# A two-layer attention kernel: the last batch in halves of positions, a reordered prologue, and another bank for theta of batch 1

### What is the reference?

```python
# layer 0, per batch: C = 256, CI = 128, N = 512
g, phi = conv(g_w, ctx).T, conv(phi_w, ctx)
theta  = conv(theta_w, x).T
y      = ((theta @ phi) / N @ g).T
x1     = batch_norm(conv(w_w, y)) + x
# layer 1, D = 32
q, k, v = conv(Wq, x1), conv(Wk, ctx), conv(Wv, ctx)
attn    = softmax(q.T @ k, axis=-1)
out     = v @ attn.T + x1
```

### What was edited?

It has three parts.

- The prologue: 9 warm-up products in place of 13; pack_b (the theta weights and the output weights) is loaded ahead of x of batch 0; ScalarE makes the high part of the theta weights, scales ww (with 1/N taken into the scale) and copies it out of PSUM, and VectorE makes the high part of x in its place; the four phi-g halves are saved ahead of three of the four low parts of v; mt of batch 0 has its own bank and waits for the phi-g halves alone; theta of batch 0 and the first projection of batch 1 take the product with the low part last; TensorE's order is ww, theta, mt, k, t1.
- Batch 1: its theta is written to pv_ps[0] in place of a bank of the ring, and waits for the projection of tile 2 to be saved in place of tile 0.
- The last batches: t1 and q of batch 15 come earlier among the products of batch 14, and eleven of those are left for the time of the last softmax, in place of nine, with 2 products on zeros in place of 8. The last batch's transposes, its products (256 columns in place of 512), its additions and its stores go by halves of the positions; ScalarE normalises rows 2 and 3 in place of VectorE.

```diff
+WARM_UP, KEEP_WARM = 9, 2
...
+        def theta_bank(a):
+            return pv_ps[0] if is_second(a) else bank("theta")
+        def mt_bank(a):
+            return s_ps[1] if is_at_most(a, 0) else bank("mt")
...
+        HALF = N // 2
+        half_pt_ps = [[ring_ps[0], ring_ps[1]], [s_ps[0], s_ps[1]]]
+        half_pv_ps = [[pv_ps[0], pv_ps[1]], [s_ps[2], s_ps[3]]]
+        def half_cols(h):
+            return slice(h * HALF, (h + 1) * HALF)
+        def half_pt(h, pair):
+            return half_pt_ps[h][pair][:].rearrange("p (i n) -> p i n", i=2)
...
+            sp.dma_start(pack_b[:], w_pack_b).then_inc(pack_b_loaded, 16)
             sp.dma_start(x_sb[0][:], x_rows[0]).then_inc(x_loaded[0], 16)
             sp.dma_start(pack_a[:], w_pack_a).then_inc(pack_a_loaded, 16)
-            sp.dma_start(pack_b[:], w_pack_b).then_inc(pack_b_loaded, 16)
             sp.dma_start(ctx_sb[1][:], ctx_rows[1]).then_inc(ctx_loaded[1], 16)
             sp.dma_start(x_sb[1][:], x_rows[1]).then_inc(x_loaded[1], 16)
...
+                if not layer0:
+                    for part in range(2 * CK):
+                        h, c = divmod(part, CK)
+                        sp.wait_ge(out_saved, count(b, CK, part + 1))
+                        sp.dma_start(out_rows[n, c][:, half_cols(h)],
+                                     out_sb[p][:, c, half_cols(h)]).then_inc(stored[p], 16)
+                    return
                 if is_at_most(b, B - 3):
...
-            act.wait_ge(x_loaded[0], 16)
-            nc.scalar.copy(x_h[:], x_sb[0][:]).then_inc(x_h_done, 1)
+            act.wait_ge(pack_b_loaded, 16)
+            nc.scalar.copy(wtheta_h[:], wtheta_raw).then_inc(wtheta_h_done, 1)
+            act.wait_ge(bn_steps, 7)
+            for c in range(CK):
+                nc.scalar.activation(ww_scaled[:, c, :], ww_raw[:, c, :], ACT.Copy,
+                                     scale=bn[:, 5, c:c + 1]).then_inc(ww_scaled_done, 1)
+            def save_ww():
+                act.wait_ge(ww_ready, 1)
+                nc.scalar.copy(ww[:], s_ps[0][:, 0:C]).then_inc(ww_saved, 1)
...
+            def save_pt_high_half(b, h):
+                for pair in range(2):
+                    act.wait_ge(pt_ready, count(b, NT, 2 * h + pair + 1))
+                    nc.scalar.copy(pt_h[:, 2 * pair:2 * pair + 2, half_cols(h)], half_pt(h, pair)).then_inc(pth_saved, 1)
...
-                nc.scalar.copy(mt[:], bank("mt")[:, 0:CI]).then_inc(mt_saved, 1)
+                nc.scalar.copy(mt[:], mt_bank(a)[:, 0:CI]).then_inc(mt_saved, 1)
...
                 if not layer1:
                     for j in pgv_order(a):
                         save_v_high(a, j)
+                    save_ww()
                     split_high(a.plus(1))
...
+                    save_pt_high_half(b, 0)
+                    normalise(b, 2)
+                    normalise(b, 3)
+                    save_pt_high_half(b, 1)
...
                 step(nc.vector.tensor_tensor(inv, inv, half, ALU.mult))
-                step(nc.vector.tensor_tensor(scale, inv, col(COL_GAMMA), ALU.mult))
+                step(nc.vector.scalar_tensor_tensor(scale, inv, 1.0 / N, col(COL_GAMMA), ALU.mult, ALU.mult))
...
+            def split_theta_weights():
+                dve.wait_ge(wtheta_h_done, 1)
+                nc.vector.tensor_tensor(wtheta_l[:], wtheta_raw, wtheta_h[:].bitcast(F32),
+                                        ALU.subtract).then_inc(wtheta_l_done, 1)
...
                                         ALU.mult).then_inc(probs_done_dve, 1)
+            def save_phig(a, j):
+                dve.wait_ge(vh_saved, count(a, NT, pgv_place(a, j)))
+                return nc.vector.tensor_tensor(phig[:, j, :], pgv_bank(j)[:, 0:PG], bpg, ALU.add)
+            def save_v_low(a, j):
+                nc.vector.tensor_tensor(v_l[a.parity][:, j, :], pgv_bank(j)[:, PG:], v_h[a.parity][:, j, :].bitcast(F32),
...
+            def save_pt_low_half(b, h):
+                for pair in range(2):
+                    tiles = slice(2 * pair, 2 * pair + 2)
+                    dve.wait_ge(pth_saved, count(b, NT, 2 * h + pair + 1))
+                    nc.vector.tensor_tensor(pt_l[:, tiles, half_cols(h)], half_pt(h, pair),
+                                            pt_h[:, tiles, half_cols(h)].bitcast(F32),
+                                            ALU.subtract).then_inc(ptl_saved, 1)
+            def save_out_half(b, h, c):
+                dve.wait_ge(pv_ready, count(b, CK, CK * h + c + 1))
+                if h == 0 and c == 0:
+                    dve.wait_ge(stored[b.parity], b.pair * (16 * CK))
+                cols = half_cols(h)
+                nc.vector.scalar_tensor_tensor(out_sb[b.parity][:, c, cols], half_pv_ps[h][c][:, 0:HALF],
+                                               vec[:, COL_BV + c:COL_BV + c + 1], x1[b.parity][:, c, cols],
+                                               ALU.add, ALU.add).then_inc(out_saved, 1)
...
                 if not layer1:
-                    split_weights(wtheta_raw, wtheta_h, wtheta_l, 1)
+                    split_theta_weights()
+                    split_x_high(a)
                     dve.wait_ge(pack_a_loaded, 16)
-                    for j in pgv_order(a):
-                        save_pgv(a, j)
-                    scale_ww()
+                    save_phig(a, 0)
+                    save_v_low(a, 0)
+                    save_phig(a, 1)
+                    save_phig(a, 2)
+                    save_phig(a, 3).then_inc(first_phig_saved, 1)
+                    save_v_low(a, 1)
+                    save_v_low(a, 2)
+                    save_v_low(a, 3)
                     save_theta_low(a)
-                    save_ww()
...
-                    save_out(b, 0)
-                    save_out(b, 1)
+                    save_pt_low_half(b, 0)
+                    save_out_half(b, 0, 0)
+                    save_pt_low_half(b, 1)
+                    save_out_half(b, 0, 1)
+                    save_out_half(b, 1, 0)
+                    save_out_half(b, 1, 1)
             run_slots(dve, slot)
...
-                if j == pgv_order(a)[0]:
+                late_ctx = is_second(a) and j == pgv_order(a)[0]
+                if late_ctx:
+                    pe.wait_ge(ctx_h_done, count(a, 1, 1))
+                elif j == pgv_order(a)[0]:
                     pe.wait_ge(ctx_l_done, count(a, 1, 1))
...
+                              late=((ctx_l_done, count(a, 1, 1)),) if late_ctx else ()).then_inc(pgv_ready, 1)
             def project_first_pgv(a):
...
             def project_theta(a):
-                pe.wait_ge(x_l_done, count(a, 1, 1))
-                pe.wait_ge(pgv_saved, count(a, NT, pgv_place(a, 0)))
+                first = is_at_most(a, 0)
+                if first:
+                    pe.wait_ge(x_h_done, 1)
+                    pe.wait_ge(wtheta_l_done, 1)
+                else:
+                    pe.wait_ge(x_l_done, count(a, 1, 1))
+                pe.wait_ge(pgv_saved, count(a, NT, pgv_place(a, 2 if is_second(a) else 0)))
+                split_product(theta_bank(a)[:],
+                              [((wtheta_h[:, kk, :], wtheta_l[:, kk, :]), (x_h[:, kk, :], x_l[:, kk, :]))
+                               for kk in range(CK)], late=((x_l_done, 1),) if first else ()).then_inc(theta_ready, 1)
+            def product_mt(a):
                 if is_at_most(a, 0):
-                    pe.wait_ge(weights_split, 2)
-                split_product(bank("theta")[:],
-                              [((wtheta_h[:, kk, :], wtheta_l[:, kk, :]), (x_h[:, kk, :], x_l[:, kk, :]))
-                               for kk in range(CK)]).then_inc(theta_ready, 1)
-            def product_mt(a):
-                pe.wait_ge(pgv_saved, count(a, NT, NT))
+                    pe.wait_ge(first_phig_saved, 1)
+                else:
+                    pe.wait_ge(pgv_saved, count(a, NT, NT))
                 for j in range(NT):
-                    last = nc.tensor.matmul(bank("mt")[:, 0:CI], phig[:, j, CI:PG], phig[:, j, 0:CI],
+                    last = nc.tensor.matmul(mt_bank(a)[:, 0:CI], phig[:, j, CI:PG], phig[:, j, 0:CI],
                                             start=(j == 0), stop=(j == NT - 1))
...
             def product_wy(a, c):
                 if c == 0:
                     pe.wait_ge(t1h_saved, count(a, 1, 1))
+                if c == 0 and is_at_most(a, 0):
...
+            def transpose_probs_half(b, h):
+                for col in range(2):
+                    j = 2 * h + col
+                    pe.wait_ge((probs_done_dve, probs_done_act)[h], count(b, 2, col + 1))
                     for i in range(NT):
-                        for j in range(NT):
-                            done = block(i, j)
-                        done.then_inc(pt_ready, 1)
+                        done = nc.tensor.transpose(half_pt(h, i // 2)[:, i % 2, col * P:(col + 1) * P],
+                                                   probs[:, j, i * P:(i + 1) * P], ident)
```

(93 more changed lines are left out.)

60 lines of the change are left out of this document (19 added, 41 removed).

### What did one profiled run look like?

The page is one execution under the profiler, slowest core; times in us unless marked ns, Lnnn a source line. Parts: engine busy times, 40 slices in busy tenths (PEclk is TensorE's granted clock), DMA queues, the critical chain, the costliest instruction groups (busy, mean ns, idle before and its releaser), DMA issues.

```text
span 330.3 us, 5879 instructions
## 1 busy us (share of the span) xinstructions
PE 321.1 (97%) x2039; PEld 246.2 (75%) x2039; DVE 230.6 (70%) x467; ACT 170.0 (51%) x424; POOL 74.7 (23%) x35
## 2 busy tenths in 40 slices
PE   8878999999999999999999999999999999999996
PEld 4656878687787868778786877868688786877754
DVE  4866867675886767677675767867577676757673
ACT  4567365372636538263562836347273644726350
POOL 0520320405022050502205041230503114050000
PEclk9999999999999999999999999999999999999999
DMA  7314050331505024050511405032150503311011
GB/s 265 117 26 152 21 196 0 91 125 36 180 2 188 26 84 131 32 183 0 152 63 56 159 32 183 0 111 103 47 167 21 193 0 94 121 39 49 2 65 64
DMA packets 16506, 29.51 MB, mean 89 GB/s; under 512 B 2032, under 2 KB 2288, under 8 KB 16496
## 3 DMA queue, kind: packets, MB, share of 16 engines
q1 hardware_dynamic: 16208, 29.30, 26.3%
q10 hardware_dynamic: 288, 0.07, 0.1%
HBM read 17.83 MB, written 8.39 MB: 79 GB/s over the span
## 4 chain that ended last, share of the span: by engine, by line
PE 90%; DVE 4%; DMA 3%; SPq 1%; ACT 1%; issue 0%
PE pv_ps L797 28%; PE ring_ps L653 25%; PE pv_ps L653 12%; PE s_ps L763 8%; PE s_ps L757 5%; PE ring_ps L720 4%; PE ring_ps L667 2%; PE ring_ps L729 2%; PE s_ps L746 2%; DMA pack_b<-w_pack_b_dram 2%; DMA k_rep<-k_rep 1%; DVE wtheta_h L491 1%; DVE negmax L501 1%; PE ring_ps L854 1%; DVE phig L516 1%; DVE v_l L517 1%
## 5 line engine op out<-in xcount | busy, mean ns | idle before, releaser
L278 POOL TENSOR_TENSOR ctx_l<-ctx_sb,ctx_h 128x1024 fp32r<-128x1024 f32 x15 | 36.0, 2401 | 197.7 <-DVE ctx_h L431 195.6
L339 ACT ACTIVATE probs<-s_ps,negmax 128x512 f32<-128x512 f32 x64 | 43.8, 695 | 41.8 <-DVE negmax L501 41.8
L797 PE MATMUL pv_ps<-pt_h,v_l 128*128 128x512 f32 x128 | 55.0, 430 | 0.0
L797 PE MATMUL pv_ps<-pt_h,v_h 128*128 128x512 f32 x128 | 52.1, 407 | 0.4 <-ACT pt_h L350 0.4
L541 DVE SCALAR_TENSOR_TENSOR out_sb<-pv_ps,vec,x 128x512 f32<-128x512 f32 x32 | 24.0, 751 | 39.5 <-PE pv_ps L797 39.5
L797 PE MATMUL pv_ps<-pt_l,v_h 128*128 128x512 f32 x128 | 50.8, 397 | 0.0
L501 DVE TENSOR_REDUCE negmax<-s_ps 128x1 f32<-128x512 f32 x64 | 39.8, 684 | 8.3 <-PE s_ps L757 8.3
L284 POOL TENSOR_TENSOR x_l<-x_sb,x_h 128x1024 fp32r<-128x1024 f32 x16 | 38.5, 2405 | 24.0 <-DVE x_h L437 15.0
L547 DVE TENSOR_TENSOR pt_l<-s_ps,pt_h 128x512 fp32r<-128x512 f32 x62 | 38.4, 679 | 0.5 <-ACT pt_h L350 0.5
L368 ACT ACTIVATE q_parts<-s_ps,vec 128x128 f32<-128x128 f32 x16 | 5.9, 368 | 62.4 <-PE s_ps L746 62.4
L350 ACT CAST pt_h<-s_ps 128x512 fp32r<-128x512 f32 x62 | 31.7, 602 | 0.2 <-PE s_ps L763 0.2
(11 more groups left out here) (103 smaller groups left out, 563.0 us busy)
## 6 DMA issues: line engine op xcount, KB each, us to landing
x_sb<-x_dram SPq DMA_DIRECT2D x16, 512.0 KB, 4.4
out_dram<-out_sb SPq DMA_DIRECT2D x32, 256.0 KB, 2.1
ctx_sb<-ctx_dram SPq DMA_DIRECT2D x15, 512.0 KB, 3.6
k_rep<-k_rep SPq DMA_DIRECT2D x48, 64.0 KB, 2.0
ctx_sb<-ctx_dram SPq DMA_DIRECT2D x2, 256.0 KB, 3.3
pgv_raw<-w_pgv_dram SPq DMA_DIRECT2D x2, 256.0 KB, 3.6
pack_b<-w_pack_b_dram SPq DMA_DIRECT2D x1, 256.0 KB, 5.8
pack_a<-w_pack_a_dram SPq DMA_DIRECT2D x1, 192.0 KB, 5.7
```

What stands on the lines that cost most here:

```text
L278: nc.gpsimd.tensor_tensor(ctx_l[b.parity][:], ctx_sb[b.parity][:], ctx_h[b.parity][:].bitcast(F32), ALU.subtract).then_inc(ctx_l_done, 1)
L339: nc.scalar.activation(probs[:, j, :], s_ps[j][:], ACT.Exp, bias=negmax[:, j:j + 1], accum_out=rowsum[:, j:j + 1]).then_inc(exp_done, 1)
L797: last = nc.tensor.matmul(pv_ps[c][:], v[p][:, i, c * P:(c + 1) * P], pt[:, i, :], start=(step == 0), stop=(step == 3 * NT - 1))
```

### What were the times without the change?

| | |
|---|---|
| median of three executions | 332.42 us |
| profiled execution, its own time | 332.09 us |
| its span on the core | 330.3 us |
| PE (TensorE matmul) busy | 321.1 us (97%) |
| PEld (TensorE weight load) busy | 246.2 us (75%) |
| DVE (VectorE) busy | 230.6 us (70%) |
| ACT (ScalarE) busy | 170.0 us (51%) |
| POOL (GpSimd) busy | 74.7 us (23%) |
| chain of waits, share by engine | PE 90%, DVE 4%, DMA 3%, SPq 1%, ACT 1% |

### Faster or slower?

The kernel now needs 1.6% less time.

The changed kernel takes 326.63 us (median of four executions, 326.25 to 326.99) where the kernel before takes 332.24 us (four, 331.59 to 332.43): a ratio of 0.9835, with a 95% interval of 0.9815 to 0.9854. That is 5.6 us less. The profiled execution took 326.25 us, and its span is 324.5 in place of 330.3 us, 5.8 us less.

The account below looks back on a forecast made before the run. From the third slot on TensorE was taken to bound the kernel, with waits bounding the two ends. Gains of 3.0 + 0.8 + 1.4 = 5.2 us were to turn 332.4 into 327.2 us, range 325.3 to 329.5 us.

Parts of the forecast that it names:

- gains at the two ends alone: Prologue 3.0, batch 1 0.8 and last batch 1.4 us; TensorE's work from the third slot on is left as it is.
- The term: Prologue: a 2.50 us cast, starting at 9.44 us when pack_b lands, is taken off VectorE; part of 3.0 us gained.
- Its times up to the written k: Prologue: mt saved by 14.6, t1 saved by 15.6 and k written by 17.2 us.
- 4.8 us later as now: Prologue: from k written at 17.2 us to the first scores at 22 us, the same distance as before the change.
- Fewer warm-up products: Prologue: the projections start at about 5.2 in place of 6.3 us, the first few still at the slower pace.
- Batch 1: Theta no longer waits 1.28 us for a ring bank; mt still waits for v's last low part; 0.8 us gained.
- The last batches: Last batch: earlier q, halves, and a smaller last addition and store together gain 1.4 us.
- The earlier q: Last batch: its scores start 0.3 us sooner.
- the narrower last addition and store: Last batch: addition on half the columns takes 0.4 in place of 0.75 us; last store half as large (0.2 us).
- the last product ends some 0.8 us sooner: Last batch by halves: first transposed-probability product near 319.1 in place of 320.95 us, but the second half waits for ScalarE's normalisation.
- The way to a slower kernel: TensorE stays slow (0.43, not 0.23 us a product) through first projections and last products: 10 us lost, 337 us; slower 0.04.

### Why was the prediction right, and where a step was off?

The change made the kernel 5.6 us faster (332.24 to 326.63 us); 5.2 us (327.2) was forecast, from gains at the two ends alone.

- **The main cause is the prologue, and in it VectorE's weight operations that GpSimd held up.** With the changed prologue the last of ScalarE's four k writes ended 3.15 us sooner (17.00 against 20.15 us), and the first scores started 4.13 us sooner. In the kernel before, the cast of the theta weights took 2.50 us and the scaling of the output weights 1.50 us, because each fell inside a subtraction of 2.4 us on GpSimd; the same two take 0.28 and 0.47 us outside of them, as the kernel before showed with pack_b (the theta and output weights) loaded ahead of x. The changed prologue alone took 328.47 us against 332.46, 4.0 of the 5.6 us. The early pack_b alone gave 0.8 us (331.10 against 331.87 us), since the projections on TensorE then bound the prologue; the changed kernel with the output weights' work back on VectorE lost 1.8 us (328.44), as the scaling took 2.29 us beside GpSimd. The parts don't add up: with pack_b early, the chain ran through the warm-up products and the projections at once, so a removed wait brought only the distance to that next chain. What the new order of mt and the phi-g halves is worth by itself was not run.
- **The prediction took the cast for 2.50 us of VectorE work to be moved; it was a wait for GpSimd.** The term came out all the same, since it left the chain either way; to that extent the number was luck. Its times up to the written k held well: mt saved at 14.1 us (14.6 forecast), t1 at 15.6 (15.6), k written at 17.0 (17.2).
- **The step that was mis-sized is the copy of k to the other row groups.** "4.8 us later as now" (from k written to the first scores) measured 3.8 us: the third of three copies of 64 KB landed 2.03 us behind its start in place of 3.33 us. Thereby the prologue brought 4.1 in place of 3.0 us. With the changed prologue the step took 3.8 to 4.1 us in four traces (the changed kernel, the prologue alone, 13 warm-up products, full width), with the old one 4.5 to 4.9 us in three. The traces point to a 16 KB DMA packet that the profile calls "instruction". In the three traces with the old prologue it ran amid the copies (22.42 to 23.59 us in the kernel before), and the last packets of the third copy, on one DMA engine of 16, started only as it ended (23.58 us; in the other two it ended at 22.65 and 22.47 us and they started at 22.63 and 22.46 us). In the four others it was through before the third copy was issued (17.20 to 18.20 us, issue at 18.61 us, in the changed kernel), and no packet was late. That they stood in line behind it is read from these times; no experiment moved the packet. Nothing in the change aimed at this 1 us; measured against the forecast it is luck.
- **Fewer warm-up products** were counted as part of the gain. In the kernel before, 9 in place of 13 changed nothing that could be measured (331.86 against 331.87 us, ratio 0.9970 to 1.0021), and 13 again in the changed kernel cost 0.15 us by the medians and 0.5 us in the traces. They matter only where the chain runs through TensorE, and then little, as far as these runs resolve.
- **Batch 1**: 0.8 us forecast, 0.69 us measured between the first and second scores. As forecast, theta no longer waits for a bank of the ring (1.28 us before), but mt still waits for the last low part of v.
- **The last batches**: 1.4 us forecast, 0.98 us measured. The earlier q gave 0.25 us (0.3 forecast) and the narrower last addition and store 0.55 us (0.55 forecast). The step that missed is "the last product ends some 0.8 us sooner". This 0.8 us has the earlier q in it, as the forecast's terms give 1.4 us only so (0.8 + 0.35 + 0.2); measured are 0.43 us, 0.25 of the q and 0.18 between the scores of batch 15 and the last addition. With the last batch in full width the addition starts 0.39 us sooner behind those scores than in the kernel before: the halves make the first product 1.04 us earlier, but the second half's transposes (0.87 us on the chain) and the wait for the first half's low part then lie behind it. With the full width back the kernel took 327.11 us, 0.5 us more than with the halves (0.33 us in the traces), and that gain is the smaller addition and store.
- **The way to a slower kernel** named in the prediction, TensorE at its slow pace through the first projections and the last products, did not occur at that size. The nearest was one trace with 9 warm-up products, where the first four of 24 projections were slow and cost 0.7 us.

The two misses, 1.1 us too little in the prologue and 0.5 us too much in batches 1 and 15, partly cancel, which is luck too.

The medians hold one thing that the traces don't show: 11 of 30 executions of the kernel before taken beside the experiments had a mean granted clock of 0.994 or 0.995 and ran at a median of 333.7 us, where the other 19 ran at 331.7; of 18 executions with the changed prologue, and of 10 of the kernel before with pack_b early, none had it. So part of the gain in the medians (0.2 us of the 4.0 us of the prologue alone) is that.

### What carries over to other kernels?

Read a VectorE operation in SBUF that is several times longer than its kind beside GpSimd's row in the timeline: if it ends just behind a GpSimd instruction, it is a wait, and moving either of them, or giving the work to ScalarE, can remove it whole. A removed wait is worth the distance to the next chain behind it and not its own length (a cast 2.2 us shorter, 0.8 us gained), so try the parts together before one is dropped. Cutting a last tile in halves makes its first product earlier, but pays at the end only by the smaller last addition and store, as long as the engine in the middle has the same work to do.

### What did the runs show of the hardware?

- A VectorE operation on two columns waits too: in the changed kernel a subtraction of 128x2 with two SBUF inputs takes 1.06 us, from 14.34 to 15.40 us, and GpSimd's subtraction ends at 15.37 us; in the kernel before, with GpSimd idle, it takes 0.15 us.
- TensorE's first products follow each other at 0.43 us for 512 columns, the lower level, and later ones at 0.23 us; the step came at different times in different executions. 9 warm-up products took 3.52 to 4.02 us and 13 took 4.84 to 5.73 us, and with the last batch in full width the first projections were still slow up to 7 us. The first scores were at 21.77 us there, 1 us later than in the changed kernel; 0.7 us of that stands already at the thirteenth projection (9.02 against 8.36 us), and 0.3 us is in the copies of k. The profile writes a granted clock of 1.00 for these stretches, so the pace is read from the starts. The Trainium skill, page "TensorE: Matmul & The Clock Gate", section "Part 1: The HAM clock gate (the "warmup" mystery)", says that the number of slow products varies from run to run of one kernel, and these traces agree.
- TensorE's clock falls in some executions and not in others of one kernel. In the profiled executions of the kernel before and the changed one, waits of 1.38 us (before the first scores) and 0.50 us cost no clock. In one of five executions with the output weights' work on VectorE the granted clock fell to the lower level behind waits of 1.35 and 0.61 us (TensorE busy for 0.67 of 2.50 us), and it took about 1.6 us more, with a mean clock of 0.995. Eleven of 30 executions of the kernel before show such a mean (0.994 or 0.995) and some 2 us more; where in them it fell is not on record.
- A 16 KB DMA packet of the kind "instruction" takes 0.9 to 1.3 us in these traces, and a copy of 64 KB during which it ran landed 3.03 to 3.48 us behind its issue, where one issued after it took 2.03 or 2.04 us.
- Products of 256 columns follow each other at 0.12 us and those of 512 at 0.23 us, so by these steps 48 of the first take 5.8 and 24 of the second 5.6 us: halving the width costs next to nothing on TensorE here.
